# A graph kernel: blanking records in one DMA, float32r parts for two gathers-by-matmul, ScalarE one-hots, and a third turning bank in attention

**Profile.** One profiled execution on the slowest core, in us unless ns is written; L12 is line 12 of the kernel. 1 busy time (PEld: TensorE's weight loads), 2 busy tenths in 40 slices (PEclk: granted clock), 3 DMA queues, 4 the chain that ended last, 5 costly groups with the idle time before them and its releaser, 6 DMA issues. The chain is left out here.

```text
span 4280.9 us, 64999 instructions
## 1 busy us (share of the span) xinstructions
PE 3726.6 (87%) x19522; PEld 2469.6 (58%) x19523; DVE 2383.0 (56%) x4238; ACT 1804.6 (42%) x3558; POOL 1909.4 (45%) x1967
## 2 busy tenths in 40 slices
PE   7999929999817999979999999976979998899984
PEld 4666614444514777747777777753545775457762
DVE  6344415555453999968888888854222344224345
ACT  1110105555412555546666666631014663036631
POOL 1888875444312666649999999920000000000001
PEclk9999969999956999989999999988999999999997
DMA  3222222121312666685555555522101000000000
GB/s 91 53 48 49 51 43 59 35 59 33 119 32 73 205 197 198 195 173 160 160 158 158 160 160 157 158 96 97 38 1 49 25 19 1 20 19 20 25 1 24
DMA packets 332609, 365.63 MB, mean 85 GB/s; under 512 B 127765, under 2 KB 272273, under 8 KB 332218
## 3 DMA queue, kind: packets, MB, share of 16 engines
q0 software_dynamic: 60928, 168.30, 15.0%
q1 hardware_dynamic: 253606, 176.95, 14.6%
q10 hardware_dynamic: 17940, 18.58, 1.3%
HBM read 312.07 MB, written 51.28 MB: 85 GB/s over the span
## 5 line engine op out<-in xcount | busy, mean ns | idle before, releaser
L302 PE MATMUL psum<-other_hot,attr_parts 125*96 125x512 bf16 (+1 forms) x2880 | 523.9, 345 | 44.1 <-DVE other_hot L366 44.1
L1626 PEld LDWEIGHTS psum<-message,scaled 128*128 128x128 f32 x2112 | 401.5, 190 | 206.2 <-issue 169.8
L282 POOL DMA_INDIRECT records<-stage,index x320 | 440.0, 1375 | 180.1 <-issue 180.1
L1626 PE MATMUL psum<-message,scaled 128*128 128x256 f32 x2112 | 514.3, 380 | 0.0
L302 PEld LDWEIGHTS psum<-other_hot,attr_parts 125*96 125x96 bf16 x2880 | 341.1, 123 | 225.9 <-DVE attr_parts L360 31.8
L1589 POOL TENSOR_SCALAR mhot<-lane,rec_m 128x128 bf16<-128x128 f16 x352 | 465.3, 1322 | 12.3
L1658 ACT ACTIVATE scaled<-mhot,rec_m 128x128 f32<-128x128 bf16 x1408 | 445.3, 390 | 2.2 <-POOL mhot L1589 2.2
L1579 POOL DMA_INDIRECT xsrc<-xs_d,rec_m x352 | 365.8, 1039 | 101.6 <-issue 64.9
L1290 POOL DMA_INDIRECT source<-p_d,rec_h x352 | 334.0, 949 | 170.0 <-issue 79.3
L1624 PE MATMUL psum<-message,scaled 128*128 128x512 f32 x704 | 359.8, 592 | 0.0
L1647 ACT ACTIVATE left<-psum 128x512 f32<-128x512 f32 x352 | 210.1, 597 | 322.6 <-PE psum L1611 322.6
(11 more groups left out here) (289 smaller groups left out, 6467.5 us busy)
## 6 DMA issues: line engine op xcount, KB each, us to landing
stack<-stack_d SPq DMA_DIRECT2D x352, 128.0 KB, 3.7
stack_d<-parts SPq DMA_DIRECT2D x176, 128.0 KB, 2.0
features<-in_edge_attr SPq DMA_DIRECT2D x20, 750.0 KB
near_by<-by_target_d SPq DMA_DIRECT2D x20, 640.0 KB, 4.0
w<-in_L_gnn_W SPq DMA_DIRECT2D x24, 512.0 KB, 4.2
record<-records SPq DMA_DIRECT2D x88, 80.0 KB
rec_h<-records SPq DMA_DIRECT2D x88, 80.0 KB
rec_m<-records SPq DMA_DIRECT2D x88, 80.0 KB
```

The source lines that it names most:

```text
L282: nc.gpsimd.indirect_dma_start(k.records[:, :], bass.IndirectOffsetOnAxis(ap=index[b][:, f:f + 1], axis=0), stage[b][:, f, :], None).then_ ...
L302: mm = nc.tensor.matmul(ps_sums[:, c0:c0 + cw], parts[n.two][:, j, f], hot[f][:, c0:c0 + cw], start=n.fixed and n.g == 0 and f == 0 and j ...
L1626: last = nc.tensor.matmul(by_kind[:, 0:2 + m:1 + m], scaled[t][:, 1 + m], message[t][:, 4 + m:8:3 - m], start=False, stop=t == SUB - 1 and ...
```

**Timings so far.**

- median of 3 runs: 4280.23 us
- profiled execution: 4282.65 us, span 4280.9 us
- busy share of the span: TensorE 87%, VectorE 56%, ScalarE 42%, GpSimd 45%
- mean granted TensorE clock: 0.942 of full
- 130 to 300 us, scatters on GpSimd (L282): 99 scatters, 140.13 us busy
- 560 to 620 us, the same, VectorE idle: 41 scatters, 47.81 us busy
- 100 to 150 us, TensorE in the feature sum: 280 bfloat16 matmuls of 427 columns on average, 50.00 us busy
- hardware-generated DMA queue 1, all uses: 253606 packets, 14.6% of 16 engines' span
- 30 to 100 us, share of the DMA engines busy: 0.37, then 0.27
- the keys' first step on VectorE: 13.09 us
- weight load, 128x128: 99 ns bfloat16 (L1317), 192 ns float32r (L1611)
- 1400 to 1800 us, in `edge_hidden`: 70 groups
- last scatter starts: 623.95 us
- last work of the sum on TensorE: within 550 to 600 us (18.18 us busy there)
- first one-hot matmul of the count stage: 647.31 us
- 1400 to 1500 us, in `edge_hidden`: TensorE 100.00, VectorE 92.33, ScalarE 56.42, GpSimd 68.93 us busy
- 3400 to 3600 us, in attention: TensorE 181.91, VectorE 81.61, ScalarE 122.74 us busy
- one pair of heads in attention: turns start at 3305.11, 3313.12 and 3321.14 us

**Reference program.**

```python
# layer 0
agg = segment_sum(edge_feat, dst)             # 40000 x 96 float32 summed onto 1250 nodes
h = relu(concat([x, agg]) @ W1 + b1); h = relu(h @ W2 + b2); y = layernorm(h @ W3 + b3)
# layer 1 (edge_dst = src, edge_src = dst)
pre = irrep_linear(x, W_pre0, b_pre0, W_pre1); p0, p1 = split_irreps(pre)
ip1 = einsum('eum,eum->eu', p1[edge_dst], p1[edge_src]) / 3.0
s0 = concat([p0[edge_dst], p0[edge_dst], ip1])
w = ssp(edge_attr @ W_f1) @ W_f2 * (ssp(s0 @ W_s1) @ W_s2)
...
# layer 3, twice
scores = einsum('ehd,ehd->eh', q[tgt], k[srcidx])      # 8 heads of 64
p = exp(scores - segment_max(scores, tgt)[tgt])
agg = segment_sum(p / s[tgt] * v[srcidx], tgt)
```

**Patch.**

- Records are blanked by one DMA over all 88 groups, issued by ScalarE at the start of the stage; the eleven smaller blanking DMAs (one for the unused end, ten for the last group of each tile) go, and with them `last_group`. The first two rounds of `use_features` no longer stand between the steps that compute the slots, and the table of groups is filled after the first chunk.
- The feature sum uses two float32r parts in place of three bfloat16 parts; one-hots are float32r in 8 buffers (16 before), and ScalarE makes those of 5 of the 16 columns (Abs, then Relu).
- `k.p1_parts` holds two float32r parts in place of three bfloat16 parts; the turned one-hots are copied out of PSUM twice, as float32r and as bfloat16.
- Attention turns its 20 blocks in six turns of 4, 4, 3, 4, 4 and 1 blocks over three banks (the third one shared in time with the mixing output), the last one before the third mixing step from the end.

```diff
+HOTS = 8
+ACT_HOTS = tuple(range(2, CHUNK, 3))
+DVE_HOTS = tuple(f for f in range(CHUNK) if f not in ACT_HOTS)
...
-        parts = [sb(f"attr_parts{b}", [EP, 3, CHUNK, EA96], BF16) for b in range(2)]
+        parts = [sb(f"attr_parts{b}", [EP, 2, CHUNK, EA96], F32R) for b in range(2)]
         other_c = [sb(f"other_c{b}", [EP, CHUNK]) for b in range(2)]
-        rest = sb("attr_rest", [EP, CHUNK, EA96])
-        hot = [sb(f"other_hot{f}", [EP, COLS], BF16) for f in range(CHUNK)]
+        hot = [sb(f"other_hot{f}", [EP, COLS], F32R) for f in range(HOTS)]
+        apart = sb("apart", [EP, COLS], F16)
...
-                def write_blanks():
-                    empty = blank[:].rearrange("p t c -> p (t c)")
-                    sp.wait_ge(blank_ready, 1)
-                    sp.dma_start(k.records[FULL * GROUP:, :].rearrange("(g p t) c -> p g (t c)", p=P, t=SUB),
-                                 empty[:, None, :].broadcast_to([P, GROUPS - FULL, SUB * REC])).then_inc(blanked, 16)
-                    sp.wait_ge(last_known, 1)
-                    for b in range(TILES):
-                        group = sp.value_load(last_group[0:1, b:b + 1], min_val=0, max_val=GROUPS - 1)
-                        sp.wait_ge(blanked, 16 * (b + 1))
-                        sp.dma_start(k.records[bass.ds(group * GROUP, GROUP), :].rearrange("(p t) c -> p (t c)", p=P),
-                                     empty).then_inc(blanked, 16)
-                def fetch_and_blank(n):
-                    fetch(n)
-                    if n.fixed and n.g == SLOTS - 1:
-                        write_blanks()
-                over_chunks(sp, fetch_and_blank)
+                over_chunks(sp, fetch)
...
-                    pool.wait_ge(blanked, 16 * (TILES + 1))
+                    pool.wait_ge(blanked, 16)
...
-                        for j in range(3):
+                        if f in ACT_HOTS:
+                            pe.wait_ge(act_hot_ready, n.g * len(ACT_HOTS) + ACT_HOTS.index(f) + 1)
+                        else:
+                            pe.wait_ge(hot_ready, n.g * len(DVE_HOTS) + DVE_HOTS.index(f) + 1)
+                        for j in range(2):
                             for c0, cw in CHUNKS:
-                                mm = nc.tensor.matmul(ps_sums[:, c0:c0 + cw], parts[n.two][:, j, f], hot[f][:, c0:c0 + cw],
+                                mm = nc.tensor.matmul(ps_sums[:, c0:c0 + cw], parts[n.two][:, j, f], hot[f % HOTS][:, c0:c0 + cw],
                                                       start=n.fixed and n.g == 0 and f == 0 and j == 0,
-                                                      stop=n.fixed and n.g == chunks - 1 and f == CHUNK - 1 and j == 2)
+                                                      stop=n.fixed and n.g == chunks - 1 and f == CHUNK - 1 and j == 1)
...
-                over_chunks(pe, add_up, sum_totals)
+                sum_totals()
+                over_chunks(pe, add_up)
...
-                    act.wait_ge(split_dve, 2 * n.g + 1)
-                    nc.scalar.activation(parts[n.two][:, 1], rest[:], ACT.Copy).then_inc(split_act, 1)
-                over_chunks(act, split)
+                act.wait_ge(blank_ready, 1)
+                act.dma_start(k.records.rearrange("(g p t) c -> p g (t c)", p=P, t=SUB),
+                              blank[:].rearrange("p t c -> p (t c)")[:, None, :].broadcast_to([P, GROUPS, SUB * REC])
+                              ).then_inc(blanked, 16)
+                def hots(n):
+                    act.wait_ge(picked, n.g + 1)
+                    for i, f in enumerate(ACT_HOTS):
+                        e = n.g * len(ACT_HOTS) + i
+                        if n.reaches(1) or i >= 1:
+                            act.wait_ge(act_hot_ready, e)
+                        nc.scalar.activation(apart[:], k.node[0:EP, :], ACT.Abs, bias=other_c[n.two][:, f:f + 1],
+                                             scale=-1.0).then_inc(apart_ready, 1)
+                        if n.reaches(1) or f >= HOTS:
+                            act.wait_ge(hot_used, n.g * CHUNK + f - HOTS + 1)
+                        act.wait_ge(apart_ready, e + 1)
+                        nc.scalar.activation(hot[f % HOTS][:], apart[:], ACT.Relu, bias=k.ones[0:EP, 0:1], scale=-1.0
+                                             ).then_inc(act_hot_ready, 1)
+                def split_and_hots(n):
+                    split(n)
+                    hots(n)
+                over_chunks(act, split_and_hots)
...
-                    dve.wait_ge(split_act, 2 * n.g + 1)
-                    if n.reaches(1):
-                        dve.wait_ge(split_dve, 2 * n.g)
-                    v.tensor_tensor(rest[:], wide[n.slot][:], part[:, 0], ALU.subtract).then_inc(split_dve, 1)
-                    dve.wait_ge(split_act, 2 * n.g + 2)
-                    v.tensor_tensor(part[:, 2], rest[:], part[:, 1], ALU.subtract).then_inc(split_dve, 1)
+                    dve.wait_ge(split_act, n.g + 1)
+                    v.tensor_tensor(part[:, 1], wide[n.slot][:], part[:, 0].bitcast(F32), ALU.subtract
+                                    ).then_inc(split_dve, 1)
                     dve.wait_ge(picked, n.g + 1)
-                    for f in range(CHUNK):
-                        if n.reaches(1):
-                            dve.wait_ge(hot_used, (n.g - 1) * CHUNK + f + 1)
-                        v.tensor_scalar(hot[f][:], k.node[0:EP, :], other[:, f:f + 1], None,
+                    for f in DVE_HOTS:
+                        if n.reaches(1) or f >= HOTS:
+                            dve.wait_ge(hot_used, n.g * CHUNK + f - HOTS + 1)
+                        v.tensor_scalar(hot[f % HOTS][:], k.node[0:EP, :], other[:, f:f + 1], None,
                                         ALU.is_equal).then_inc(hot_ready, 1)
...
-                use_features(Turn(0, 0, SLOTS, chunks))
...
-                use_features(Turn(0, 1, SLOTS, chunks))
...
+                def place_groups():
+                    st.done(v.tensor_scalar(group_tile[:], group_no[:], grp_start[:, 1:2], None, ALU.is_ge))
...
                 def fill(n):
                     add_keys(n)
-                    if n.reaches(2):
-                        use_features(n)
-                over_chunks(dve, fill)
+                    use_features(n)
+                over_chunks(dve, fill, place_groups)
...
+    k.p1_parts = keep("p1_parts", [P, TILES * 2 * 384], F32R)
...
-                split3(k, nc.vector, st, p1[:, :, 0:384], [pv[:, :, i] for i in range(3)], rest2[:])
+                pv = k.p1_parts[:].rearrange("p (t i c) -> p t i c", t=TILES, i=2)
+                st.done(nc.vector.tensor_copy(pv[:, :, 0], p1[:, :, 0:384]))
+                st.settle()
+                st.done(nc.vector.tensor_tensor(pv[:, :, 1], p1[:, :, 0:384], pv[:, :, 0].bitcast(F32), ALU.subtract))
...
+        hot_t = [sb(f"hot_t{b}", [P, GROUP], F32R) for b in range(2)]
+        hot_tb = [sb(f"hot_tb{b}", [P, GROUP], BF16) for b in range(2)]
...
-                    for j in range(3):
+                    for j in range(2):
                         last = nc.tensor.matmul(ps_target[t % 2], hot_t[n.two][:, t * P:(t + 1) * P],
-                                                k.p1_parts[:, bass.ds(row_tile * (3 * 384) + j * 384, 384)],
-                                                start=j == 0, stop=j == 2)
+                                                k.p1_parts[:, bass.ds(row_tile * (2 * 384) + j * 384, 384)],
+                                                start=j == 0, stop=j == 1)
...
+                                                    hot_tb[n.two][:, at], start=False, stop=False)
...
-                    s.activation(hot_t[n.two][:], ps_hot, ACT.Copy).then_inc(hot_copied, 1)
+                    s.activation(hot_t[n.two][:], ps_hot, ACT.Copy)
+                    s.activation(hot_tb[n.two][:], ps_hot, ACT.Copy).then_inc(hot_copied, 1)
...
+        turns = ((0, 4, 0, -1), (4, 4, 1, -2), (8, 3, 2, None), (11, 4, 0, 0), (15, 4, 1, 1), (19, 1, 0, 3))
+        loads_a_pair = len(turns)
...
+        ps_t = [k.psum[:, 5], k.psum[:, 6], k.psum[:, 7]]
...
-                def turn(n, j):
+                def turn(n, j, l):
                     e = (tiles0 + n.g) * pairs_a_tile + j
-                    pe.wait_ge(raised, 2 * e + 2)
-                    for l in range(loads_a_pair):
-                        if n.reaches(1) or j * loads_a_pair + l >= 2:
-                            pe.wait_ge(turned_out, e * loads_a_pair + l - 1)
-                        for i in range(4):
-                            c0 = (2 * l + i // 2) * P
-                            last = nc.tensor.transpose(ps_t[(j + l) % 2][:, i * P:(i + 1) * P],
-                                                       s[j % 2][i % 2][:, c0:c0 + P], k.ident[:])
-                        last.then_inc(turned, 1)
-                def mix(n, j):
+                    b0, blocks, bank, before = turns[l]
+                    if l == 0:
```

(109 more changed lines are left out.)

**Outcome.** Change in run time: -2.5%.

The changed kernel takes 4172.31 us (median of 4 runs, 4170.49 to 4174.23) against 4281.07 us before (median of 4 runs): a ratio of 0.9745, 95% interval 0.9728 to 0.9762, some 109 us less. The forecast was 4175 us.

A forecast was written before the change was run, and what follows sets the result against it. GpSimd's scatters were taken to set the first stage's end, and TensorE to be full in the edge stage with VectorE close behind. Gains of 68 + 6 + 18 + 13 = 105 us led from 4280 to 4175 us, range 4110 to 4235 us.

The forecast's parts named there:

- Scatters start sooner: First stage: slots known at 37 us and a blanking DMA started at once let the scatters start 38 us sooner.
- Scatters run faster because VectorE and TensorE stop sooner, 30 us: First stage: scatter pitch is 1.72 us with VectorE active, 1.46 after it stops; an earlier stop gives 30 us more.
- TensorE's saving in the feature sum hides behind GpSimd: First stage: GpSimd's 320 scatters set the end, so TensorE's own saving adds nothing to the 68 us.
- The split of the table ahead of the edge stage, 6 us: Ahead of the edge stage: the split drops three of five passes, gaining 6 us.
- Edge stage, 18 us with at most 7% to come: Edge hidden stage: 8 target matmuls instead of 12 gain 0.2 us in 88 groups; VectorE caps it at 7% of 500 us.
- The second copy of the one-hots, which was feared: Edge stage, in the strongest way to slower: with float32r weight loads it slows each group by 0.3 us.
- Attention, 13 us: Attention: third bank removes about 0.8 us of TensorE stalls, ScalarE's late exponentials leave 0.16 us in each of 80 pairs.

**Why the total was right and three of its terms were not.**

**The main cause of the outcome** is not one: three separate stages each lost 32 to 40 us, shown by putting each part alone into the kernel before. The scatters that start 41 us earlier give 31.6 us (4250.35 us), the two float32r parts of the target table 39.5 us (4242.39 us), the third turning bank and the late last block in attention 31.9 us (4250.04 us). That the total was met within 3 us is luck: one term was 33 us too high, two were 20 us too low each.

**Scatters start sooner: right.** The forecast had 38 us for slots that are known earlier and a blanking DMA that starts at once; the first scatter moved from 88.0 to 46.8 us, since the slots no longer wait for two rounds of one-hots (known at 40.3 instead of 68.1 us) and ten blanking DMAs in a row no longer follow. The large DMA landed near 44 us where 50 was estimated, so it did not become the new wait; the load of the first edge attributes ended at 45.3 us and did.

**Scatters run faster because VectorE and TensorE stop sooner, 30 us: wrong, and this is the step that failed.** The forecast took these 30 us without a sum; at its two pitches, 1.72 us a scatter beside a busy VectorE and 1.46 beside an idle one (the starts of the rows are 1.49 apart), they ask for some 115 scatters more beside an idle one. The run from the first to the last scatter grew from 535.9 to 542.9 us, and so the scatters that start 41 us earlier end only 34 us earlier. Their pace does hang on VectorE: with its one-hots cut to 64 of 1280 columns the run fell to 494.3 us and the kernel from 4172.31 to 4122.59 us. With ScalarE's one-hots cut likewise it stayed at 543.3 us. The 320 scatters took 440.0 us before and 446.9 us after the change, 398.3 with VectorE's one-hots thinned, where undisturbed ones of 1.187 us would take 380. So VectorE's wide operations lengthened them by 60 us before and by 67 us after. The change does not lower VectorE's work beside the scatters. Before, 320 one-hots and two subtractions per chunk took 161.7 + 35.2 + 35.1 = 232.0 us in the stage, two of twenty rounds of it ahead of the first scatter; after, 220 one-hots and one subtraction take 202.1 + 35.1 = 237.2 us, all beside or after it. ScalarE took 5 of 16, yet each of the others now writes float32r and lasts longer, 950 instead of 578 ns: the groups by line of the stretch up to the last scatter, before and after (count, busy us, mean ns),

```profile
L366 DVE TENSOR_SCALAR other_hot<-node,other_c 125x1280 bf16<-125x1280 f16 x320 | 161.7, 578 | 8.5 <-PE psum L302 8.5
```

```profile
L373 DVE TENSOR_SCALAR other_hot<-node,other_c 125x1280 fp32r<-125x1280 f16 x220 | 202.1, 950 | 91.9 <-PE psum L288 88.4
L366 DVE TENSOR_TENSOR attr_parts<-features,attr_parts 125x1536 fp32r<-125x1536 f32 x20 | 35.1, 1756 | 1.9 <-ACT attr_parts L303 1.9
```

Nor does VectorE stop sooner as seen from the scatters: its one-hots end at 518 instead of 550 us, 72 us ahead of the last scatter's start where it was 74. The staging buffers, and with them the loads and VectorE's next chunk, wait for the scatters (VectorE waits 132.6 us in all for loads of `stage` after the change, 224.4 before). That a busier VectorE lengthens a scatter agrees with the Trainium skill, SBUF — State Buffer, section "SBUF: two separate sides": it says that GpSimd writes the descriptors of its own DMAs and is locked out of the port pair that it shares with VectorE while VectorE runs an operation in a two-port mode, that an operation with two SBUF inputs takes the pair too against a GpSimd operation that reads SBUF, and that on the engines' side nothing but this pair is contended. The trace has 1.19 us for a scatter alone, 2.73 us where it starts under a subtraction of 1.76 us with two SBUF inputs, 1.46 to 1.74 us beside one-hots of 1280 columns, and no change of the run with ScalarE's share thinned. A scatter that starts under a subtraction waits for its end: with the one-hots thinned, 19 of 20 such scatters ended 1.05 to 1.07 us after the subtraction had. How a wide one-hot, which lengthens a scatter by 0.3 to 0.5 us in these rows, holds it was not taken apart here.

**TensorE's saving in the feature sum hides behind GpSimd: right.** With three bfloat16 parts kept and only the early blanking, the count stage starts at 615.8 us, with two float32r parts and ScalarE's help at 612.5 us.

**The split of the table ahead of the edge stage, 6 us: the size right, the count wrong.** It gained 6.4 us. The forecast said that three of five passes over the table go. The kernel before makes four of them on VectorE (2.16, 4.16, 2.16 and 4.16 us), and the change leaves two, 6.32 us less.

**Edge stage, 18 us with at most 7% to come: the mechanism right, the size too small.** The stage lasts 468.5 instead of 504.5 us, 36.0 us or 0.41 us a group, where 0.2 was forecast. The term that was mis-sized is the price of a float32r matmul. The forecast had at most 0.32 us for 512 columns against 0.21 in bfloat16; at these prices, cut to 384 columns, eight cost as much as twelve (1.92 against 1.89 us), and the 0.2 us does not follow from them. In the trace after, four of 384 columns start 0.79 us before the next operation, 0.198 us each, while six bfloat16 ones took 0.97 us, 0.162 each. So TensorE saves 12 x 0.162 - 8 x 0.198 = 0.36 us a group there; the other 0.05 us was not taken apart. The ceiling that VectorE sets was real and was reached: its work before, 92% of the stage, comes to 465 us, it is busy 350 of 350 us after, and leaving out four of the remaining eight matmuls made the stage only 1.2 us shorter (467.3 us). The second copy of the one-hots, which was feared, cost nothing that shows: ScalarE has 245 of 350 us of work.

**Attention, 13 us: the mechanism half right, the size too small.** The third bank removed the stalls as forecast: mixing starts 2.49 instead of 3.33 us after the turn. The forecast had 0.8 us for that, 0.84 came, and then gave nearly all of it back to ScalarE's exponentials, which start only behind the last block's copy. This pay-back is the term that was mis-sized. In the trace they begin at 3228.81 us and are read out at 3231.59, just before the turn at 3231.68 that needs them; that turn starts 2.35 us after the scores, exactly as before. So they come in time, though barely: before, they were read out 1.29 us ahead of the turn. What is paid back is 0.41 us in the mixing (2.74 instead of 2.33 us), 0.26 of it the sixth turn that stands in it; the rest was not taken apart. The period fell by 0.44 us, in 80 pairs 35 us; alone, the part gave 31.9 us.

Thus 68 + 18 + 13 = 99 us were forecast for the first stage, the edge stage and attention. Between marks in the two traces they gained 34.8 + 38.0 + 32.6 = 105.4 us: an error of 33 us one way and two of 20 us the other.

**What to carry to other kernels.**

When another engine sets a stage's end, ask what lengthens that engine's instructions, and price the work of the engine that disturbs it in the new form, operand types included: fewer operations of a wider type may be more (here 220 one-hots of 950 ns for 320 of 578 ns). Check a forecast by its terms at stage marks, not by its total. Once a stage has two engines at 90% or more, the second one's busy time is the ceiling of the gain. In the edge stage it left 39.5 us, of which the change brought 36.0, and halving the relieved matmuls once more brought only 1.2 us beyond that.

**What was not expected of the hardware.**

What is left of the disturbance once VectorE's one-hots are 64 columns wide comes from the subtractions alone. The scatter run is then 494.3 us against 320 x 1.49 = 477 us. Its scatters took 398.3 us where 380 would be undisturbed, and the 18 us between them lie in the 20 scatters that started under a subtraction; beside the 220 thin one-hots a scatter took 1.21 us at most, as good as alone.

The 7.2 MB of blanks, 640 bytes a packet, landed in 40.8 us beside the first loads. The keys, loaded at the same time, came 2.7 us later (first step on VectorE at 15.76 instead of 13.09 us), the first edge features 3.3 us later (first step on ScalarE at 22.26 instead of 18.97 us). The first edge attributes for the records came only at 45.3 us, 5 us after the slots were known; how much of that wait the blanks cost was not taken apart.
